# Four matmuls of ones, behind a wait, ahead of the last transposes of TensorE's program

## The chip, the cores and the metric

The kernel runs on the 8 cores of one Trainium2 chip, as one program with other inputs on each core. The metric is the device time of the slowest core in microseconds (us). The median of three runs before the change is 216.12 us. Cores do not talk to each other. Each core has TensorE (PE in the profile, PEld its weight loads), VectorE (DVE), ScalarE (ACT), GpSimd (POOL) and the queue SP that issues the transfers.

## The reference

Two transformer layers on `x` of (2, 1024, 256), all in float32. Cut to what matters:

```python
x = x + L0_xattn(layernorm(x), ctx, ...)      # block-local cross attention on 64 keys, 8 heads
x = x + L0_ffn(layernorm(x), W1, b1, W2, b2)  # 8 groups of tokens, each with its own weights, no activation
x = x + L1_xattn(layernorm(x), ctx, ctx, ...) # sigmoid attention, 16 heads of 16
x = x + L1_ffn(layernorm(x), ...)             # soft mixture: every token and 1024 slots

xn = rms_norm(x, gamma_x); se = rms_norm(slot_embeds, gamma_slot)
logits = einsum('bsd,etd->bset', xn, se)      # tokens x 1024 slots
slots = einsum('bsd,bset->betd', xn, softmax(logits, over tokens))
h = gelu(slots @ w1); processed = h @ w2
out = einsum('bnd,bsn->bsd', processed, softmax(logits, over slots))
```

## The kernel before

A core owns 256 tokens (one *group*) of one batch and computes the first three blocks for all four groups of that batch, since the mixture at the end needs all 1024 tokens; it writes only its own group. The numbers of groups run from 0 to 3 and the letters A, B, C, D name the four layer norms, D the one ahead of the mixture. Products are made in three matmuls of a high and a low part in `fp32r` (`split3`, lines 287 to 289), and each operand is split by ScalarE, which copies the high part, and VectorE, which subtracts it from the source to give the low part (line 603).

The order of everything is one long list of steps, `ORDER` from line 50. Each engine runs through the list and takes the steps that it knows, in the written order; semaphores join the engines. A step of the same name can stand for TensorE (`xT.D.3`) and, as `xT_out.D.3`, for ScalarE and VectorE. The steps near the change are:

- `stats`, `aggr`, `rstd`, `normed`: the layer norm of one group. VectorE's `normed.D.3` writes `lnD` (line 639) and counts `ln_readyD`.
- `xT.D.g`: TensorE waits for `lnD` of group g and for `xT_lod` of two turns before, since the results alternate between two PSUM banks; then four transposes (line 876). The turn of each `xT` step is its place in the table `XT_TURN`, made from the list; there are 16, and `xT.D.2` and `xT.D.3` are the last two, with turns 14 and 15.
- `xT_out.D.g`: ScalarE copies the high part `xTD_hi` (line 448), VectorE writes the low part `xTD_lo` (line 603) and counts `xT_lod`.
- `L_part.m.g`: the logits of 128 slots (tile m) and of the tokens of group g, six matmuls of 256 columns that need `xT_lod` of that group's turn. `L_part.0.3` is the first that needs group 3. Whole tiles follow as `L.m`, in matmuls of 512 columns.
- `warm`: at the start of the program, four matmuls of ones into bank 7 (line 915), six times.

The semaphore `xT_lod` counts low parts in VectorE's order, and there `normed.D.3` stands ahead of `xT_out.D.2`:

```python
val_out.3.1 normed.D.2 xT_out.D.1 L_part.1.0 normed_out.D.2 proj_out.3 proj.3 stats.D.3 aggr.D.3 normed.D.3 rstd.D.3
xT_out.D.2 L_part.0.1 xT.D.2 L_part.2.0 xT_out.D.3 normed_out.D.3 L_part.1.1 xT.D.3 L_out.0 L_out.1 L_out.2 L_part.0.2
```

Of the kernel before, what the change touches and what calls it, by code (L numbers as in the profile page):

```python
# [23 lines left out]
P = 128  # L24
# [46 lines left out]
val.2.1 aggr.D.1 normed_out.D.0 xT.D.0 query_out.3 val_out.2.1 xT_out.D.0 sig_out.3.0 rstd.D.2 normed.D.1 sig.3.0 proj_out.2  # L71
sig_out.3.1 stats.D.2 proj.2 sig.3.1 xT.D.1 aggr.D.2 L_part.0.0 val.3.0 sig_out.3.2 sig_out.3.3 normed_out.D.1 val.3.1
val_out.3.1 normed.D.2 xT_out.D.1 L_part.1.0 normed_out.D.2 proj_out.3 proj.3 stats.D.3 aggr.D.3 normed.D.3 rstd.D.3
xT_out.D.2 L_part.0.1 xT.D.2 L_part.2.0 xT_out.D.3 normed_out.D.3 L_part.1.1 xT.D.3 L_out.0 L_out.1 L_out.2 L_part.0.2
L_part.0.3 L_part.1.2 L_part.2.1 T_out.0 T_out.1 L_out.3 L_out.4 L_part.2.2 L_out.5 own_top.1 L_part.1.3 L_part.2.3 own_top.2
L.3 T.0 T_out.2 w1.0 S_out.0 T_out.3 own_top.3 w1.1 T.1 T_out.4 L.4 L.5 T.2 S.0 w1.2 T.3 L_out.6 L.6 T.4 T.5 T_out.5 S.1 L.7
own_top.4 T.6 S.2 w2.0 w1.3 own_top.5 L_out.7 own_top.6 T.7 S_out.1 hidden.0.0 T_out.6 slot_rec S_out.2 hidden.0.1 own_topT
# [11 lines left out]
XT_TURN = {s[1:]: n for n, s in enumerate(s for s in STEPS if s[0] == "xT")}  # L89
# [13 lines left out]
def build(nc, x, packed, wq0T, wk0, wv0, wo0, bo, fw, fb2, wkv1T, wqo1T, slot, slotT, w1, w2, out):  # L103
    es = ExitStack()
    with es:
# [3 lines left out]
        def place(name, cols, kb, dt=F32):  # L109
            return nc.alloc_sbuf_tensor_at(name, [P, cols], dt, offset=base + int(kb * KB))  # L110

        def sem(name):
            return es.enter_context(nc.semaphore(name))
# [4 lines left out]
        ones = place("ones", P, 11)  # L118
# [105 lines left out]
        bank = [psum[:, i * 512:(i + 1) * 512] for i in range(8)]  # L224
# [26 lines left out]
        xT_psum, xT_hid, xT_lod = sem("xT_psum"), sem("xT_hi_done"), sem("xT_lo_done")  # L251
# [607 lines left out]
        def _(pe_):  # L859
            mm = nc.tensor.matmul  # L860
# [41 lines left out]
            def project_ctx(b, w, done):  # L902

                for ct in range(4):
                    for k in range(KT):
                        last = mm(bank[b][:, ct * KEYS:(ct + 1) * KEYS], w[:, k * 512 + ct * P:k * 512 + (ct + 1) * P],  # L906
                                  hcT[:, k * KEYS:(k + 1) * KEYS], start=k == 0, stop=k == KT - 1, skip_group_check=True)
                last.then_inc(done, 1)

            def warm(turn):  # L910
# [3 lines left out]
                for _ in range(WARM_UP):  # L914
                    mm(bank[7][:, 0:P], ones[:, :], ones[:, :], start=True, stop=True, skip_group_check=True)  # L915

            def keys():
                pe_.wait_ge(hc_ready, 1)
                pe_.wait_ge(in_k0, 16)
                project_ctx(0, wk0s, k0_psum)  # L920
# [119 lines left out]
            def sig_(g, half):  # L1040

                pe_.wait_ge(q_lod, g + 1)
                if g == 0 and half == 0:
                    pe_.wait_ge(kc_lod, 1)
                    pe_.wait_ge(x_ready["B"], GROUPS)
                    pe_.wait_ge(vc_made, 1)
                else:
                    pe_.wait_ge(s_sig, 4 * g + 2 * half)
                for ct in range(KT):
                    for n, (keys, q) in enumerate(((kc_hi, q_lo), (kc_lo, q_hi), (kc_hi, q_hi))):  # L1050
                        for i in range(2):
                            rows = slice(PC * (2 * half + i), PC * (2 * half + i + 1))
                            last = mm(bank[6 + i][:, ct * GT:(ct + 1) * GT], keys[rows, ct * P:(ct + 1) * P],  # L1053
                                      q[g % 2][rows, ct * GT:(ct + 1) * GT], start=n == 0, stop=n == 2, skip_group_check=True)
                            if ct == KT - 1 and n == 2:
                                last.then_inc(s_psum, 1)
# [127 lines left out]
            def project(b):  # L1184
# [6 lines left out]
                for u in range(2):  # L1191
# [3 lines left out]
                    if b == 3:  # L1195
                        last.then_inc(y_psum, 1)

            steps = {"warm": warm, "keys": keys, "values": values, "heads_k": heads_k, "heads_v": heads_v, "xT": xT, "l1_keys": l1_keys, "l1_values": l1_values, "scores": scores, "probsT": probsT, "attend": attend,
                     "fuse": fuse, "ffn": ffn, "query": query, "sig": sig_, "val": val, "proj": proj, "L_part": L_part, "L": L, "T": weights_T, "S": slots, "hidden": hidden, "mix": mix, "own_topT": own_topT, "spread": spread, "own_sumT": own_sumT, "project": project}
            for name, *which in STEPS:  # L1200
                if name in steps:
# [66 lines left out]
```

## Time and profile before

| | us |
|---|---|
| median of 3 runs | 216.12 |
| lowest, highest | 215.83, 233.47 |
| the profiled execution | 215.93 |
| its span on the slowest core | 213.8 |
| spans of the 8 cores | 212.0 to 213.8 |

The span runs from a core's first to its last instruction; the profiled execution's time is somewhat longer than it. The clock in the views is the granted clock of TensorE, 1.00 for 2.4 GHz and 0.50 for 1.2 GHz, as a mean over the stretch. A timeline row has the start and the duration of an instruction, or of several equal ones (x4), then the engine, the line in the kernel, the operation, the tile written and those read, the sizes, and in brackets how long the engine was idle before it and who ended that. Matmuls are pipelined: one that lasts 0.28 us starts 0.12 us after the one before it, so the distance of the starts is what one of them costs. An f32 matmul that isn't split shows as two records, so x8 is four matmuls.

### The profile page before, as it was taken

Reading aid. Unit: us, or ns where it says so; the run is one execution under the profiler, and the core shown is the slowest. Engines: PE = TensorE matmul, PEld = TensorE weight load, DVE = VectorE, ACT = ScalarE, POOL = GpSimd, SP = SyncE. Lnnn points to the kernel's source line nnn. Section 1 sums busy time; section 2 is a strip of 40 time slices with the busy share of each in tenths; the row PEclk is TensorE's granted clock in tenths of the full one; section 3 lists DMA queues with packets and bytes.
Section 4 is the critical chain, followed back from the end, with each engine's and each line's share of the span. In section 5 each row is a group of like instructions: output and inputs, shape, how many; then the busy total and the mean of one; then the engine's idle time right before and its main releaser. Section 6 shows DMA issues by size and latency. Waiting matters only on the chain.

```text
span 213.8 us, 3934 instructions; the slowest of 8 cores (212.0 to 213.8 us)
## 1 busy us (share of the span) xinstructions
PE 206.0 (96%) x1576; PEld 185.4 (87%) x1576; DVE 130.1 (61%) x277; ACT 93.4 (44%) x165; POOL 41.3 (19%) x53
## 2 busy tenths in 40 slices
PE   8999999999899999899889999999999999999995
PEld 8997899899698789677779899999988998999994
DVE  0037878586996587675755484647589457722351
ACT  2003430417461755575245776563655552613140
POOL 5001703011460312133320000002000092300300
PEclk9999999999999999999979999999999999999999
DMA  5999778999000000600410000000000000000001
GB/s 140 286 328 351 266 197 262 316 343 342 21 5 0 3 0 2 199 0 3 135 61 0 3 0 0 3 0 0 0 3 2 0 3 2 0 0 3 0 0 49
DMA packets 4915, 17.78 MB, mean 83 GB/s; under 512 B 545, under 2 KB 929, under 8 KB 4386
## 3 DMA queue, kind: packets, MB, share of 16 engines
q1 hardware_dynamic: 4898, 17.54, 25.5%
q8 instruction: 12, 0.20, 0.4%
q14 instruction: 5, 0.04, 0.1%
HBM read 17.27 MB, written 0.26 MB: 82 GB/s over the span
## 4 chain that ended last, share of the span: by engine, by line
PE 91%; DVE 5%; issue 1%; ACT 1%; POOL 1%; DVEq 0%; POOLq 0%
PE psum L287 19%; PE psum L288 18%; PE psum L289 18%; PE psum L1006 13%; PE psum L915 4%; PE psum L876 4%; PE psum L1119 3%; PE psum L1053 3%; PE psum L906 2%; PE psum L1069 1%; DVE small L613 1%; DVE xs L652 1%; PE psum L890 1%; PE psum L934 1%; PE psum L947 1%
## 5 line engine op out<-in xcount | busy, mean ns | idle before, releaser
L1006 PE MATMUL psum<-w12r 128*128 128x256 f32 x128 | 30.3, 380 | 0.0
L1006 PEld LDWEIGHTS psum<-w12r 128*128 128x128 f32 x128 | 23.2, 190 | 2.7
L570 ACT ACTIVATE hf<-psum,small 128x512 f32<-128x512 f32 x16 | 10.9, 689 | 23.1 <-PE psum L289 21.3
L806 DVE CAST h_hi<-hf 128x512 fp32r<-128x512 f32 x16 | 7.3, 457 | 18.3 <-ACT hf L570 18.1
L287 PE MATMUL psum<-e_lo,xn_hi 128*128 128x256 f32 x64 | 18.3, 287 | 0.0
L289 PE MATMUL psum<-e2T_hi,h_hi 128*128 128x256 f32 x64 | 18.1, 283 | 0.0
L288 PE MATMUL psum<-e2T_hi,h_lo 128*128 128x256 f32 x64 | 18.1, 283 | 0.0
L289 PE MATMUL psum<-e_hi,xn_hi 128*128 128x256 f32 x64 | 18.1, 283 | 0.0
L288 PE MATMUL psum<-e_hi,xn_lo 128*128 128x256 f32 x64 | 18.1, 283 | 0.0
L287 PE MATMUL psum<-e2T_lo,h_hi 128*128 128x256 f32 x64 | 18.1, 283 | 0.0
L287 PE MATMUL psum<-xTD_lo,se_hi 128*128 128x256 f32 (+1 forms) x44 | 16.0, 363 | 0.5 <-DVE xTD_lo L603 0.5
L427 POOL TENSOR_TENSOR w_lo<-w_f,w_hi 128x512 fp32r<-128x512 f32 x4 | 6.3, 1563 | 52.1 <-ACT w_hi L448 52.1
L401 POOL TENSOR_TENSOR small<-small 128x2 f32<-128x2 f32 x16 | 11.8, 738 | 20.3 <-DVE small L630 19.3
L603 DVE TENSOR_TENSOR e_lo<-psum,e_hi 128x1024 fp32r<-128x1024 f32 x8 | 9.7, 1222 | 9.8 <-ACT e_hi L448 9.8
L540 ACT ACTIVATE ef<-psum,small 128x1024 f32<-128x1024 f32 x8 | 9.7, 1208 | 13.0 <-DVE small L780 13.0
L288 PE MATMUL psum<-xTD_hi,se_lo 128*128 128x256 f32 (+1 forms) x44 | 15.2, 346 | 0.0
L289 PE MATMUL psum<-xTD_hi,se_hi 128*128 128x256 f32 (+1 forms) x44 | 15.2, 346 | 0.0
L526 ACT ACTIVATE sig<-psum 128x512 f32<-128x512 f32 x16 | 8.8, 596 | 11.7 <-PE psum L1053 11.7
L399 POOL TENSOR_SCALAR small<-small 128x2 f32<-128x2 f32 x12 | 3.6, 301 | 51.1 <-DVE small L621 51.1
L603 DVE TENSOR_TENSOR h_lo<-hf,h_hi 128x512 fp32r<-128x512 f32 x16 | 13.0, 814 | 0.6
L287 PE MATMUL psum<-w_lo,slT_hi 128*128 128x512 f32 x32 | 13.0, 406 | 0.0
L288 PE MATMUL psum<-w_hi,slT_lo 128*128 128x512 f32 x32 | 12.5, 392 | 0.0
(200 smaller groups left out, 576.4 us busy)
## 6 DMA issues: line engine op xcount, KB each, us to landing
w12r<-in_fw SPq DMA_DIRECT2D x16, 512.0 KB, 13.5
w_f<-in_w SPq DMA_DIRECT2D x2, 1024.0 KB, 5.0
xs<-in_x SPq DMA_DIRECT2D x4, 256.0 KB, 13.0
slot_s<-in_slot SPq DMA_DIRECT2D x1, 1024.0 KB, 12.4
se_f<-in_slotT SPq DMA_DIRECT2D x1, 1024.0 KB, 18.8
wk0s<-in_wk SPq DMA_DIRECT2D x1, 512.0 KB, 7.9
wv0s<-in_wv SPq DMA_DIRECT2D x1, 512.0 KB, 8.8
wq0s<-in_wq0T SPq DMA_DIRECT2D x1, 512.0 KB, 11.5
```

What stands on the lines that cost most here:

```text
L287: nc.tensor.matmul(outp, lhs[0], rhs[1], start=start, stop=False, skip_group_check=True)
L288: nc.tensor.matmul(outp, lhs[1], rhs[0], start=False, stop=False, skip_group_check=True)
L289: return nc.tensor.matmul(outp, lhs[0], rhs[0], start=False, stop=stop, skip_group_check=True)
L401: g_.tensor_tensor(sc["rs" + ch], sc["ve" + ch], sc["mhalf"][:, 0:2], ALU.pow).then_inc(rs_ready[ch], 1)
L526: a_.activation(sig[j][:, :], bank[6 + j % 2], ACT.Sigmoid, scale=DH1 ** -0.5).then_inc(s_sig, 1)
L540: a_.activation(ef[m % 3][:, :], pair(("L", m)), ACT.Exp, bias=sc["ncol"][:, m:m + 1], scale=sc["rss"][:, m:m + 1], accum_out=sc["zcol"][: ...
L570: a_.activation(hf[half][:, :], bank[4 + half], ACT.Gelu, scale=sc["rcol"][:, m:m + 1]).then_inc(g_act, 1)
L603: v_.tensor_tensor(dst, src, f(hi), ALU.subtract).then_inc(done, 1)
L806: v_.tensor_copy(h_hi[m % 4][:, part], hf[half][:, :]).then_inc(g_hi, 1)
L876: last = nc.tensor.transpose(xT_bank(ch, g)[:, k * GT + u * P:k * GT + (u + 1) * P], lnx[ch][:, u * D + k * P:u * D + (k + 1) * P], ident)
L915: mm(bank[7][:, 0:P], ones[:, :], ones[:, :], start=True, stop=True, skip_group_check=True)
L1006: last = mm(bank[5][:, m * D:(m + 1) * D], w12r[g % WBUFS][:, w1c + m * P:w1c + (m + 1) * P], w12r[g % WBUFS][:, w2c:w2c + D], start=c == ...
```

## The change

A step `fill` is added for TensorE and put ahead of `xT.D.3`. It waits until `xT_lod` has reached 15 of 16, and then makes four matmuls of ones, of 128 columns, into the first 128 columns of bank 0, the bank of `xT.D.2`. Nothing reads them.

```diff
-xT_out.D.2 L_part.0.1 xT.D.2 L_part.2.0 xT_out.D.3 normed_out.D.3 L_part.1.1 xT.D.3 L_out.0 L_out.1 L_out.2 L_part.0.2
+xT_out.D.2 L_part.0.1 xT.D.2 L_part.2.0 xT_out.D.3 normed_out.D.3 L_part.1.1 fill xT.D.3 L_out.0 L_out.1 L_out.2 L_part.0.2
@@ -914,6 +914,12 @@
+            def fill():
+
+                pe_.wait_ge(xT_lod, len(XT_TURN) - 1)
+                for _ in range(4):
+                    mm(bank[(len(XT_TURN) - 2) % 2][:, 0:P], ones[:, :], ones[:, :], start=True, stop=True, skip_group_check=True)
+
@@ -1195,7 +1201,7 @@
-            steps = {"warm": warm, "keys": keys, ...
+            steps = {"warm": warm, "fill": fill, "keys": keys, ...
```

TensorE's program before, from the last matmul of `L_part.1.1` into `L_part.0.2` (`xT_lo_done` is `xT_lod`, `pack` holds the identity, L876 is a transpose):

```order
L289 MATMUL psum<-xTD_hi,se_hi 128x256
L876 MATMUL psum<-pack,lnD 128x128 [waits xT_lo_done,ln_readyD]
L876 MATMUL psum<-pack,lnD 128x128 x3
L287 MATMUL psum<-xTD_lo,se_hi 128x256 [waits c_lo_done,xT_lo_done]
L288 MATMUL psum<-xTD_hi,se_lo 128x256
```

And now:

```order
L289 MATMUL psum<-xTD_hi,se_hi 128x256
L921 MATMUL psum<-ones 128x128 [waits xT_lo_done]
L921 MATMUL psum<-ones 128x128 x3
L876 MATMUL psum<-pack,lnD 128x128 [waits xT_lo_done,ln_readyD]
L876 MATMUL psum<-pack,lnD 128x128 x3
L287 MATMUL psum<-xTD_lo,se_hi 128x256 [waits c_lo_done,xT_lo_done]
L288 MATMUL psum<-xTD_hi,se_lo 128x256
```

The four matmuls of ones and their wait stand ahead of the transposes; all else keeps its place.

VectorE's program in the same place, the same before and after (L628 and L630 belong to the layer norm's statistics of group 3):

```order
L628 TENSOR_SCALAR small<-small 128x2 [waits st_readyD]
L630 TENSOR_TENSOR small<-small 128x2 [waits fl_done]
L639 TENSOR_SCALAR lnD<-xs,small 128x256 [waits xT_psum,xn_lo_done,rs_readyD]
L639 TENSOR_SCALAR lnD<-xs,small 128x256
L603 TENSOR_TENSOR xTD_lo<-psum,xTD_hi 128x2x256 [waits xT_hi_done] x2
L776 TENSOR_REDUCE small<-psum 128x1 [waits l_psum]
```

Nothing moved here: the two low parts, of `xT.D.2` and of `xT.D.3`, come behind the last `lnD`.

## Rows read from the trace of the kernel before

**Rows 1.** The page: its head and the busy time of TensorE (us, share, instructions).

```profile
span 213.8 us, 3934 instructions; the slowest of 8 cores (212.0 to 213.8 us)
...
PE 206.0 (96%) x1576; PEld 185.4 (87%) x1576; DVE 130.1 (61%) x277; ACT 93.4 (44%) x165; POOL 41.3 (19%) x53
```

**Rows 2.** The cores: span and mean granted clock of each.

```profile
core 0: 213.8 us, clock 0.992
core 1: 212.9 us, clock 1.000
core 2: 212.6 us, clock 1.000
...
core 5: 213.8 us, clock 0.992
```

**Rows 3.** TensorE's waits: who, for whom, us in total, times, longest.

```profile
PE psum L876 <- DVE lnD L639: 1.3, 1, 1.3
...
PE psum L287 <- DVE xTD_lo L603: 0.5, 1, 0.5
```

**Rows 4.** Chain that ended last: start, us, what; core 0, then core 2.

```profile
211.04 0.13 PE psum L289
...
209.60 0.13 PE psum L289
```

**Rows 5.** Timeline, TensorE, core 0: start, us, operation, [idle before <-releaser].

```profile
104.12 0.60 PE L876 MATMUL psum<-pack,lnD 128*128 128x128 f32 x4
...
105.75 0.28 PE L288 MATMUL psum<-xTD_hi,se_lo 128*128 128x256 f32 x1
105.87 0.28 PE L289 MATMUL psum<-xTD_hi,se_hi 128*128 128x256 f32 x1
107.43 0.66 PE L876 MATMUL psum<-pack,lnD 128*128 128x128 f32 x4 [1.28 <-DVE lnD L639]
108.03 0.39 PE L287 MATMUL psum<-xTD_lo,se_hi 128*128 128x256 f32 x1
...
109.50 0.58 PE L287 MATMUL psum<-xTD_lo,se_hi 128*128 128x256 f32 x1 [0.49 <-DVE xTD_lo L603]
...
110.30 0.41 PE L287 MATMUL psum<-xTD_lo,se_hi 128*128 128x256 f32 x1
110.52 0.41 PE L288 MATMUL psum<-xTD_hi,se_lo 128*128 128x256 f32 x1
```

**Rows 6.** Timeline, core 2, TensorE and its weight loads.

```profile
108.06 0.19 PEld L287 LDWEIGHTS psum<-xTD_lo,se_hi 128*128 128x128 f32 x1 [0.18 <-DVE xTD_lo L603]
...
109.53 0.38 PE L287 MATMUL psum<-xTD_lo,se_hi 128*128 128x256 f32 x1 [0.49 <-DVE xTD_lo L603]
```

**Rows 7.** Chain that ended last, core 0: ScalarE's copy behind the transposes.

```profile
108.12 0.61 ACT xTD_hi L448
```

**Rows 8.** Stretches, core 0: us, busy us by engine, PEclk, DMA share, GB/s.

```profile
108.00:110.00 2.00, 1.51 (x9) 1.28 (x9) 0.69 (x1) 1.86 (x3) 0.69 (x1) 0.86 0.00 0
110.00:112.00 2.00, 2.00 (x11) 2.00 (x10) 0.82 (x1) 0.54 (x1) 0.58 (x1) 0.50 0.00 0
112.00:114.00 2.00, 2.00 (x15) 2.00 (x15) 0.57 (x2) 1.29 (x3) 0.00 (x0) 0.79 0.00 0
```

**Rows 9.** The same view of core 5, one stretch.

```profile
110.00:112.00 2.00, 2.00 (x12) 2.00 (x10) 0.83 (x1) 0.52 (x1) 0.57 (x1) 0.50 0.00 0
```

**Rows 10.** Timeline, VectorE, core 0: the two low parts.

```profile
107.29 0.68 DVE L603 TENSOR_TENSOR xTD_lo<-psum,xTD_hi 128x512 fp32r<-128x512 f32 x1
108.75 0.69 DVE L603 TENSOR_TENSOR xTD_lo<-psum,xTD_hi 128x512 fp32r<-128x512 f32 x1 [0.78 <-ACT xTD_hi L448]
```

**Rows 11.** Chain that ended last, core 0: matmuls of ones, two records to each.

```profile
0.98 6.71 PE psum L915 x32
...
9.42 0.89 PE psum L915 x8
...
13.83 0.95 PE psum L915 x8
```

More of the change, by code:

```diff
@@ L1196, in project @@
                         last.then_inc(y_psum, 1)
-            steps = {"warm": warm, "keys": keys, "values": values, "heads_k": heads_k, "heads_v": heads_v, "xT": xT, "l1_keys": l1_keys, "l1_values": l1_values, "scores": scores, "probsT": probsT, "attend": attend,
+            steps = {"warm": warm, "fill": fill, "keys": keys, "values": values, "heads_k": heads_k, "heads_v": heads_v, "xT": xT, "l1_keys": l1_keys, "l1_values": l1_values, "scores": scores, "probsT": probsT, "attend": attend,
                      "fuse": fuse, "ffn": ffn, "query": query, "sig": sig_, "val": val, "proj": proj, "L_part": L_part, "L": L, "T": weights_T, "S": slots, "hidden": hidden, "mix": mix, "own_topT": own_topT, "spread": spread, "own_sumT": own_sumT, "project": project}
```

## The prediction

> **What bounds the kernel now.** I read the cores first. The profiled run is 215.93 us; its slowest core spans 213.8 us, so 2.13 us lie outside the span. TensorE is busy for 206.0 us of it [rows 1]. Cores 0 and 5 are the slowest and the only ones whose granted clock is not 1.000; core 1 is the slowest of the others with 212.9 us, and core 2 has 212.6 us [rows 2].
>
> The waits of TensorE say where it can still be helped or hurt. The one ahead of the last transposes is 1.3 us, the last one of all 0.5 us [rows 3], and the second stands at 109.5 us. The list has no wait of TensorE after that one: what is late there is late at the end. The difference of the chains of two cores tells the same: core 0's last matmul piece is at 211.04 us and core 2's at 209.60, 1.44 us apart [rows 4], although core 0 was 0.03 us ahead at 109.50 against 109.53 [rows 5, 6]. Of what was lost there, nothing came back in 100 us.
>
> Then the stretch itself. On core 0 the matmuls of `L_part.1.1` stop with one that starts at 105.87 us; TensorE idles 1.28 us until the normalised tile `lnD` is there; the transposes `xT.D.3` start at 107.43 and are followed without idle time by `L_part.0.2` at 108.03; then it idles 0.49 us and starts `L_part.0.3` at 109.50 [rows 5]. What lies between the transposes and that start is a chain of three: transposes 0.66, ScalarE's copy 0.61, VectorE's low part 0.69 us, and the steps from one to the next [rows 5, 7, 10]. `L_part.0.2` runs beside it and costs nothing.
>
> The granted clock falls there. Core 0 has 0.86 in the 2 us from 108, 0.50 from 110 and 0.79 from 112, core 5 has 0.50 in the same place [rows 8, 9]: the lower level, 1.2 GHz, from about 109.44 us (0.14 x 2 us / 0.5 = 0.56 us before 110) to about 112.85. Neighbouring matmuls start 0.22 us apart there, against 0.12 at 105.75 us [rows 5]. The price is the 1.44 us above and the 0.03 us that core 0 was ahead, 1.47 us. Before the fall TensorE had worked little since 106.15 us. Core 2 has the same schedule to 0.03 us and its clock did not fall, so the schedule makes the fall possible and something else picks the core.
>
> **The change.** It removes nothing. It adds four f32 matmuls of 128 columns and one wait, and moves no other instruction; no DMA, no work for VectorE, ScalarE or GpSimd.
>
> *The wait.* The fill asks for 15 finished low parts, that is, for the one of `xT.D.2`. VectorE's program has that low part behind `normed.D.3`, which makes `lnD` for the last transposes. So the fill waits for something later than what the transposes wait for. The low part starts at 107.29 and takes 0.68 us, ready at 107.97 [rows 10]; from the end of the other low part to TensorE's start it is 109.50 - 109.44 = 0.06 us [rows 5, 10]. The fill can start at 108.03 us. Core 2 confirms that date: its weight load for `L_part.0.2`, which waits for the same 15, is released by that low part at 108.06 [rows 6]. So the fill does not lie in the idle 1.28 us at all; the idle stretch grows from 1.28 to 1.28 + 0.60 = 1.88 us.
>
> *The four matmuls.* Eight records, four matmuls, of ones take 0.89 us in one place and 0.95 in another; at the start of the program 32 records took 6.71, or 1.68 for four, at the slower pace [rows 11]. I take 0.89, the nearest: same operation and shape, TensorE already in work at the full rate. The ends are 0.89 and 1.68.
>
> *What is behind it.* TensorE's queue holds everything behind the wait: the transposes, now at 108.03 + 0.89 = 108.92 instead of 107.43, 1.49 us later. Transposes behind running work took 0.60 us and those behind the idle time 0.66 [rows 5], so 0.06 goes back: 1.43 us. The copy, the low part and `L_part.0.3` wait for the transposes one after the other and move by the same 1.43, to 110.93 us. `L_part.0.2`, six matmuls, is still covered by that chain (0.61 + 0.69 us against 6 x 0.12). ScalarE's copy of `lnD`, its table load and GpSimd's low part of it are behind the same transposes, move equally and delay nobody more than TensorE itself.
>
> The Trainium skill (TensorE: Matmul & The Clock Gate, section Back-to-back issue gap) has a table in which a 128-column matmul at the full rate takes 134 cycles, some 56 ns. By that the fill would be 4 x 0.056 = 0.22 us and the time 0.67 us less than my sum, 216.7 us. The row has 0.22 us for each of these f32 matmuls, and the row decides.
>
> *The clock.* What the fill can give back is at most the 1.47 us of a core that falls. The work in the thin stretch grows by 0.89 us and the stretch by 1.43, so I see no strong reason for the fall to go or to become frequent. The slowest core decides, and eight cores draw.
>
> *Sum.* 213.8 + 1.43 = 215.23 us of span, plus 2.13 outside: 217.36, so 217.4 us. The profiled run lies 0.19 us under the median of 216.12 and 0.10 over the lowest of the runs; I leave that out. Against the median the forecast is +0.6%.
>
> **Rivals.**
> - *Delay, clock held everywhere.* The fill's work keeps the clock up on all cores. Then the slowest is core 1: 212.9 + 1.43 + 2.13 = 216.5 us. For it: the fall is on two of eight cores only, so little may tip it. Against it: the idle stretch gets longer, not shorter. The skill (the same page, section What's actually happening) says that the clock follows how busy TensorE was recently, that activity releases the throttle; read that way the added work is a gain, and this case is what it gives here.
> - *Clock falls earlier.* With 1.88 us idle the fall comes before the fill. Four matmuls take 1.68 instead of 0.89, the transposes some 0.35 more: 212.9 + 1.43 + 0.79 + 0.35 = 215.5, and 217.6 us in all, since the rest of the slow time lies under the chain of copies. Practically my forecast.
> - *Fall lasts twice as long, or strikes twice.* 213.8 + 1.43 + 1.47 = 216.7, 218.8 us. Nothing in the trace shows a second one; the longer idle time is all that speaks for it.
> - *Not slower.* The wait is over before the idle stretch, and the four matmuls fit into it: 0.89 against 1.28 us. The transposes stay at 107.43. With a fallen clock that is 215.9 us, without one 212.9 + 2.13 = 215.0. It decides if the low part of `xT.D.2` were done by 107.43 - 0.89 = 106.54 us. Rows 10 have it finished at 107.97, and VectorE takes its instructions in the written order, so this is nearly excluded.
>
> **How the numbers follow.** Delay with a fallen clock on the slowest core 0.55; delay with the clock held 0.27; fall earlier 0.06; doubled fall 0.08; not slower 0.04. The likeliest gives 217.4. From 216.3 to 218.3 us the range takes in the first three (0.88, less what medians scatter, 0.3 us between the lowest run and the median, and a fill of 0.95), and leaves out the doubled fall and the not slower case. A measurement here tells about 2% from no change, 211.8 to 220.4 us: only more than a doubled fall comes over it, 0.02; nothing reaches the other side, 0.01; within it 0.97.
>
> **What would show it.** In the profile after: idle time of about 1.9 us ahead of the ones, released by VectorE's `xTD_lo` and not by `lnD`; four matmuls of ones in about 0.9 us; transposes at about 108.9 and `L_part.0.3` at about 110.9; on undisturbed cores spans of 213.4 to 214.3 us (212.0 to 212.9 before, plus 1.43). The number of cores with a clock under 1.000 tells the first two cases apart. The forecast is wrong if the ones start before 107.43 us, if the transposes do not move by their end, or if waits after 111 us appear that take the delay up.

## The result: slower by 0.84%

| | before | after |
|---|---|---|
| median of 22 runs, us | 217.88 | 218.29 |
| lowest | 215.83 | 217.29 |
| the profiled execution | 215.93 | 217.29 |
| spans of the 8 cores in it | 212.0 to 213.8 | 213.6 to 215.2 |

The ratio is 1.0084, 95% interval 1.0061 to 1.0107, that is +1.3 to +2.3 us. The median before holds disturbed runs, in which a core shows a lower clock for long, and the one after none; the ratio leaves them out, so it is the figure to go by. With 218.29 us after, it puts the kernel before at 218.29 / 1.0084 = 216.5 us.

The cores after, against [rows 2]:

```profile
core 0: 214.4 us, clock 0.992
core 1: 215.0 us, clock 0.998
core 2: 214.0 us, clock 0.999
...
core 5: 215.2 us, clock 0.988
core 6: 214.8 us, clock 0.994
core 7: 214.8 us, clock 0.988
```

TensorE's waits after, on the slowest core (5), against [rows 3]:

```profile
PE psum L921 <- DVE xTD_lo L603: 1.9, 1, 1.9
```

The wait for `lnD` is gone from the list and one for the low part `xTD_lo` has come, 1.9 us instead of 1.3. The stretch on core 2, whose clock held, in the timeline after, against [rows 5, 6, 10]:

```profile
107.18 0.68 DVE L603 TENSOR_TENSOR xTD_lo<-psum,xTD_hi 128x512 fp32r<-128x512 f32 x1
...
107.92 1.16 PE L921 MATMUL psum<-ones 128*128 128x128 f32 x8 [1.88 <-DVE xTD_lo L603]
...
108.91 0.60 PE L876 MATMUL psum<-pack,lnD 128*128 128x128 f32 x4
...
110.92 0.38 PE L287 MATMUL psum<-xTD_lo,se_hi 128*128 128x256 f32 x1 [0.70 <-DVE xTD_lo L603]
```

The low part ends at 107.86 and releases the ones 0.06 us later, behind 1.88 us of idle time. The transposes start 0.99 us behind the ones.

To weigh the whole on one core, without the scatter of what comes before the stretch, take the distance from the last matmul of `proj.3` to TensorE's last matmul. Core 2, timeline of TensorE, first before and then after:

```profile
103.31 0.28 PE L289 MATMUL psum<-wqo_hi,o_hi 128*128 128x256 f32 x1
...
209.44 0.28 PE L289 MATMUL psum<-w_hi,u_hi 128*128 128x256 f32 x1
```

```profile
103.17 0.28 PE L289 MATMUL psum<-wqo_hi,o_hi 128*128 128x256 f32 x1
...
210.83 0.28 PE L289 MATMUL psum<-w_hi,u_hi 128*128 128x256 f32 x1
```

106.13 us before, 107.66 after: +1.53 us. I call this the *distance*. On cores with full clock it repeats within 0.07 us in every kernel below. Core 5 after, whose clock fell, has 108.57 us (103.66 to 212.23), 0.9 more.

The stretches of core 5 after, against [rows 8, 9]:

```profile
106.00:108.00 2.00, 0.53 (x5) 0.32 (x3) 1.15 (x5) 0.00 (x0) 0.70 (x1) 1.00 0.92 332
108.00:110.00 2.00, 1.59 (x11) 1.59 (x12) 0.35 (x1) 0.00 (x0) 0.00 (x0) 0.83 0.44 184
110.00:112.00 2.00, 1.87 (x10) 1.57 (x8) 0.69 (x1) 1.41 (x3) 0.23 (x1) 0.50 0.00 0
```

The clock (0.83 from 108, 0.50 from 110) now falls while the ones and the transposes run, about 0.9 us after the ones have started. On core 7 it falls about 1.3 us after their start. Three of eight cores (0, 5, 7) fall here, two did before. In this profile cores 4 to 7 also show a clock of 0.81 between 54 and 58 us, far ahead of the stretch; that is why core 6 has a mean of 0.994 without a fall here, and the distance leaves it out.

### The profile page after: what moved, and what is told of

Read it like the earlier page. It is cut to its first block, busy times and chain, and to the rows that moved or that the text cites. A ratio compares the mean times of both kernels' runs of the same rounds, so it can differ in the third digit from the quotient of the medians.

```text
span 215.2 us, 3950 instructions; the slowest of 8 cores (213.6 to 215.2 us)
## 1 busy us (share of the span) xinstructions
PE 207.3 (96%) x1584; PEld 186.5 (87%) x1584; DVE 130.2 (61%) x277; ACT 93.4 (43%) x165; POOL 41.1 (19%) x53
## 4 chain that ended last, share of the span: by engine, by line
PE 80%; DMA 7%; DVE 5%; SPq 2%; issue 1%; ACT 1%; POOL 1%; DVEq 0%
PE psum L287 19%; PE psum L289 18%; PE psum L288 18%; PE psum L1012 11%; DMA w12r<-in_fw 7%; PE psum L876 4%; PE psum L1125 3%; PE psum L1059 3%; PE psum L1075 1%; DVE small L613 1%; DVE xs L652 1%; DVE lnC L639 1%; PE psum L890 1%; POOL small L401 1%; DVE xTD_lo L603 1%
```

## The experiments

Three things could make the loss: the longer wait, the four matmuls, and more falls of the clock. Two series of four kernels ran on one chip, each against the kernel before. A *fall* is a core whose mean clock in a run is 0.995 or less; falls are counted over all cores of the runs that the ratio uses, wherever in the kernel they lie. The cores of one run may not be independent, so small differences of these counts say little. The edits of the first four and of the one with ones and then the wait are shown against the change, the other two against the kernel before.

| kernel | ratio (95%) | distance at full clock | mean span at full clock | falls |
|---|---|---|---|---|
| before, first series | 1 | 106.13 | 212.61 | 24 of 152 |
| before, second series | 1 | 106.13 | 212.60 | 45 of 208 |
| wait only | 1.0116 (1.0068 to 1.0165) | 106.74 | 213.17 | 36 of 48 |
| ones into the other bank | 0.9979 (0.9952 to 1.0007) | 106.13 | 212.70 | 0 of 88 |
| eight ones | 1.0124 (1.0087 to 1.0160) | 108.58 | 215.09 | 31 of 48 |
| low part first, and the change | 0.9989 (0.9964 to 1.0015) | 106.14 | 212.69 | 0 of 80 |
| the change again | 1.0073 (1.0033 to 1.0113) | 107.68 | 214.39 | 33 of 80 |
| low part first, no ones | 1.0000 (0.9962 to 1.0037) | 106.14 | 212.67 | 18 of 80 |
| ones, then the wait | 1.0039 (0.9998 to 1.0080) | 106.74 | 213.27 | 7 of 88 |
| real work in the idle times | 0.9922 (0.9890 to 0.9954) | 104.75 | 211.26 | 2 of 80 |

**Wait only.** The wait without the matmuls:

```diff
                 pe_.wait_ge(xT_lod, len(XT_TURN) - 1)
-                for _ in range(4):
-                    mm(bank[(len(XT_TURN) - 2) % 2][:, 0:P], ones[:, :], ones[:, :], ...)
```

> The change's wait without its four matmuls. Theory A (place: everything behind the wait moves to the end undiminished): TensorE's idle time ahead of the last transposes is 1.88 us, transposes 0.60 us later than before, time +0.6 us (+0.3%), of which a more frequent fall of the clock could make +1.0. Rival B (the matmuls alone cost, the wait is covered): +0.0 us. Rival C (clock: the loss is that more cores lose the full clock because the idle stretch is longer): three or more of eight cores under 0.995 at 107 to 114 us and nearly the whole +1.8 us without any matmul.

The distance grew by 0.61 us, as theory A has it, but the time rose by 2.5 us (interval 1.5 to 3.6), as much as with the change or more: three of four cores fall, four to seven of the eight in each of its six runs, against none to four in the 19 before. The mean span over all cores rose by 1.45 us (212.87 to 214.32), 0.84 more than the delay. In its profile seven of eight fell; two of them, cores 4 and 7, for about twice as long as the others. The cores, and core 4's stretches:

```profile
core 3: 213.9 us, clock 1.000
core 4: 215.4 us, clock 0.983
...
core 7: 215.3 us, clock 0.983
```

```profile
108.00:110.00 2.00, 1.31 (x11) 1.09 (x11) 0.69 (x1) 1.42 (x3) 0.24 (x1) 0.77 0.00 0
110.00:112.00 2.00, 2.00 (x9) 2.00 (x10) 0.37 (x1) 0.98 (x1) 1.03 (x1) 0.50 0.00 0
112.00:114.00 2.00, 2.00 (x12) 2.00 (x11) 1.01 (x2) 0.85 (x1) 0.00 (x0) 0.50 0.00 0
114.00:116.00 2.00, 2.00 (x11) 2.00 (x11) 0.00 (x0) 0.81 (x3) 0.00 (x0) 0.52 0.00 0
```

Core 4 has the lower level for some 6.8 us (2 us x (0.23 + 0.50 + 0.50 + 0.48) / 0.5), against 3.4 on core 0 before [rows 8], and a distance of 109.34 us, 2.6 over its 106.74. Delay and clock both cost, so rival C, the clock, holds beside A. The doubled fall, a rival of the prediction, exists.

**Ones into the other bank.** The low part of `xT.D.2` is not waited for, since the ones go where the transposes will write anyway:

```diff
-                pe_.wait_ge(xT_lod, len(XT_TURN) - 1)
+                pe_.wait_ge(xT_lod, len(XT_TURN) - 2)
                 for _ in range(4):
-                    mm(bank[(len(XT_TURN) - 2) % 2][:, 0:P], ...)
+                    mm(bank[(len(XT_TURN) - 1) % 2][:, 0:P], ...)
```

> The same four matmuls, but into the bank of the last transposes and behind the wait for 14 low parts instead of 15, which is long met. Theory A: they start at once behind L_part.1.1, about 0.12 us after its last, take 0.9 to 1.0 us and end 0.2 to 0.3 us before lnD is there; the last transposes start 1.4 to 1.5 us after L_part.1.1 as before, spans of cores at full clock unchanged. Time 0.0 us if the clock falls as before, and as much as -1.0 us (-0.4%) if the filled idle time holds it on all cores. Rival C (it is the number of f32 matmuls of ones that costs, wherever they stand): +0.9 us.

TensorE on core 2:

```profile
107.22 0.28 PE L289 MATMUL psum<-xTD_hi,se_hi 128*128 128x256 f32 x1
107.34 1.06 PE L921 MATMUL psum<-ones 128*128 128x128 f32 x8
108.78 0.66 PE L876 MATMUL psum<-pack,lnD 128*128 128x128 f32 x4 [0.39 <-DVE lnD L639]
```

The ones follow the last matmul 0.12 us later, and 0.39 us of idle time is left. The distance is the old 106.13 us, and no core fell in 11 runs. The cost of the change is the place, not the work. The ratio 0.9979 is not told from 1: fewer falls are worth little here, as the section on the prediction says.

**Eight ones** instead of four, behind the change's wait:

```diff
-                for _ in range(4):
+                for _ in range(8):
```

> The change with eight matmuls of ones instead of four. Theory A: each costs 0.22 us at full clock, transposes another 0.89 us later, time +0.85 to +0.9 us over the change, that is +2.6 us (+1.2%) over the kernel before. Rival (more work in the thin stretch holds the clock, gain up to 1.4 us on the slowest core): +1.2 to +1.6 us over the kernel before, no more than the change itself, with no core falling at 107 to 114 us.

TensorE on core 0 (clock held) and core 7 (clock fallen):

```profile
108.00 2.05 PE L921 MATMUL psum<-ones 128*128 128x128 f32 x16 [1.88 <-DVE xTD_lo L603]
109.89 0.60 PE L876 MATMUL psum<-pack,lnD 128*128 128x128 f32 x4
```

```profile
108.00 3.20 PE L921 MATMUL psum<-ones 128*128 128x128 f32 x16 [1.88 <-DVE xTD_lo L603]
111.00 1.06 PE L876 MATMUL psum<-pack,lnD 128*128 128x128 f32 x4
```

1.89 us for eight at full clock, 3.00 where it falls under way. The distance is 0.91 us over the change's, so each further one costs 0.23 us. More work behind the idle time does not prevent the fall: 31 of 48 against 33 of 80 with four. The rival is out.

**Low part first, and the change.** VectorE writes the low part of `xT.D.2` in the gap ahead of `normed.D.3`:

```diff
-... stats.D.3 aggr.D.3 normed.D.3 rstd.D.3
-xT_out.D.2 L_part.0.1 ...
+... stats.D.3 aggr.D.3 xT_out.D.2 normed.D.3 rstd.D.3
+L_part.0.1 ...
```

> The change, with VectorE's low part of xT.D.2 written ahead of normed.D.3 instead of behind it, where VectorE was idle for 0.82 us. Theory A: the low part (0.68 us) ends at about 106.55 us, the fill starts some 0.5 us behind L_part.1.1 and ends at about 107.6, the transposes move by 0.1 to 0.2 us, and time is +0.1 to +0.2 us over the kernel before, with the same four matmuls and the same wait; -0.8 if the clock then holds on all cores. Rival (fill costs wherever it waits): +1.4 us.

VectorE and TensorE on core 2:

```profile
105.88 0.69 DVE L603 TENSOR_TENSOR xTD_lo<-psum,xTD_hi 128x512 fp32r<-128x512 f32 x1
...
106.62 1.16 PE L921 MATMUL psum<-ones 128*128 128x128 f32 x8 [0.34 <-DVE xTD_lo L603]
106.78 0.74 DVE L639 TENSOR_SCALAR lnD<-xs,small 128x256 f32<-128x256 f32 x2 [0.21 <-POOL small L401]
...
107.62 0.61 PE L876 MATMUL psum<-pack,lnD 128*128 128x128 f32 x4
```

The same wait and the same ones cost 0.01 us of distance here, and no core fell. The whole of the loss hung on the order of two of VectorE's instructions.

**The change again**, on the chip of the others, for the counts.

> The change once more, on the chip that it shares with the other kernels of this call. Delay theory (only the 1.5 us, the clock falls on as many cores as before): spans of cores at full clock 212.6 + 1.55 = 214.1 to 214.2 us, some 16% of the cores with one fall as in the runs of the kernel before, time +1.5 us (+0.7%). Delay and clock: the same spans at full clock, but 35% or more of the cores with a fall, fallen cores 0.6 to 1.4 us longer, time +1.8 to +2.3 us.

The distance is 107.68 us, and falls come on 33 of 80 cores against 45 of 208, so they are more frequent, as the second theory has it. What they cost is another matter. A fall costs about 1.45 us of distance in the kernel before and 0.9 in the change, so they make 0.22 x 1.45 = 0.31 us of the mean core before and 0.41 x 0.9 = 0.37 now: an estimate of 0.06 us more. The mean span over all cores, fallen or not, went from 213.00 to 214.72, +1.72 us, against 1.55 of distance. The time, +1.6 us (0.7 to 2.4), does not tell the two theories apart: the delay carries nearly all of the loss, and a part of the clock in it is not shown.

**Low part first, no ones:**

```diff
-... stats.D.3 aggr.D.3 normed.D.3 rstd.D.3
-xT_out.D.2 L_part.0.1 ...
+... stats.D.3 aggr.D.3 xT_out.D.2 normed.D.3 rstd.D.3
+L_part.0.1 ...
```

> The kernel before with the low part of xT.D.2 ahead of normed.D.3 in VectorE's order, without any matmul of ones. If the ones were what kept the clock up in the kernel with that order and the fill: falls on about 16% of the cores as before (12 to 20 of 100), idle time ahead of the last transposes 1.28 us, time +0.0 us. If the order of VectorE did it: no fall on any core, as in that kernel.

Time, distance and falls (18 of 80, idle time 1.28 us) are those of the kernel before. So it was the ones in the idle time that kept the clock in the kernel with both.

**Ones, then the wait:**

```diff
             def fill():
+                pe_.wait_ge(xT_lod, len(XT_TURN) - 2)
+                for _ in range(4):
+                    mm(bank[(len(XT_TURN) - 1) % 2][:, 0:P], ...)
                 pe_.wait_ge(xT_lod, len(XT_TURN) - 1)
-                for _ in range(4):
-                    mm(bank[(len(XT_TURN) - 2) % 2][:, 0:P], ...)
```

> Four matmuls of ones into the bank of the last transposes at once behind L_part.1.1, and behind them the change's wait for 15 low parts. Delay theory: TensorE idles about 1.0 us behind the ones until the low part of xT.D.2, the transposes move by 0.60 us as with the wait alone, spans at full clock 213.2 us. Clock: the ones stand in the idle time, so few cores fall (under 16%, against 36 of 48 with the wait alone), time +0.6 us (+0.3%) where the wait alone had +2.5. If the falls come from the delay itself, not from the length of idle time: over half of the cores fall and the time is as with the wait alone.

TensorE on core 4, and two of core 2's waits with its stretches from 22 us:

```profile
105.79 1.06 PE L921 MATMUL psum<-ones 128*128 128x128 f32 x8
107.82 0.66 PE L876 MATMUL psum<-pack,lnD 128*128 128x128 f32 x4 [0.98 <-DVE xTD_lo L603]
```

```profile
PE psum L1013 <- DMA w12r<-in_fw: 1.3, 1, 1.3
PE psum L876 <- DVE xTD_lo L603: 1.0, 1, 1.0
```

```profile
22.00:24.00 2.00, 0.67 (x3) 0.56 (x3) 1.83 (x6) 0.00 (x0) 0.66 (x2) 0.82 1.02 374
24.00:26.00 2.00, 2.00 (x6) 1.64 (x5) 2.00 (x6) 1.06 (x1) 0.77 (x2) 0.50 1.00 345
26.00:28.00 2.00, 2.00 (x11) 1.68 (x10) 0.62 (x4) 0.55 (x2) 2.00 (x2) 0.83 0.97 385
```

The delay is that of the wait alone, 0.61 us, and the falls all but go: 7 of 88 against 36 of 48. The two in its profile, on cores 2 and 5, are not in our stretch but at 22 to 28 us, behind a late piece of weights. So the delay as such does not make the falls; the idle time does, 1.88 us with the wait alone and 0.98 here. Whether its longest piece or its sum counts is not told apart.

**Real work in the idle times**, the version that the others point to:

```diff
-... aggr.D.3 normed.D.3 rstd.D.3
-xT_out.D.2 ... L_part.1.1 xT.D.3 L_out.0 L_out.1 L_out.2 L_part.0.2
-L_part.0.3 L_part.1.2 L_part.2.1 T_out.0 T_out.1 L_out.3 L_out.4 L_part.2.2 L_out.5
+... aggr.D.3 xT_out.D.2 normed.D.3 rstd.D.3
+... L_part.1.1 L_part.2.1 L_part.0.2 xT.D.3 L_out.0 L_out.1 L_out.2
+L_part.1.2 L_part.2.2 L_part.0.3 T_out.0 T_out.1 L_out.3 L_out.4 L_out.5
```

> No matmul of ones: the idle times are given to the kernel's own matmuls. The low part of xT.D.2 goes ahead of normed.D.3 on VectorE, L_part.2.1 and L_part.0.2 ahead of the last transposes on TensorE, L_part.1.2 and L_part.2.2 between them and L_part.0.3. Expected: both idle times, 1.28 and 0.49 us, all but go, no core falls, spans at full clock 212.6 - 1.6 = 211.0 us, time -1.6 to -2.0 us (-0.8%) against the kernel before. Rival (the later start of the logits' first tiles costs VectorE and ScalarE what TensorE gains): -0.5 us or less.

TensorE on core 2, and one of its waits:

```profile
107.82 0.28 PE L289 MATMUL psum<-xTD_hi,se_hi 128*128 128x256 f32 x1
107.95 0.66 PE L876 MATMUL psum<-pack,lnD 128*128 128x128 f32 x4
```

```profile
PE psum L287 <- ACT own_l L542: 0.4, 1, 0.4
```

The transposes follow 0.13 us behind the last real matmul; both idle times are gone. The distance falls by 1.38 us, not by 1.6: 0.4 us comes back as a new wait of TensorE for ScalarE's `own_l`, what the rival meant, at a quarter of its size. With 0.9922 of the time (0.9890 to 0.9954) it beats the kernel before and the change.

## Why the prediction was right or wrong

The path of the delay came out as written: a longer wait, four matmuls behind it, and nothing that takes them up. Three steps failed: the base that the sum starts from (0.54 us too low), the start of the ones behind idle time, a term put at nothing (0.10 us), and the frequency of the falls.

**The wait: right.** Idle time 1.88 us, released by `xTD_lo`, as written. The wait alone adds 0.61 us to the distance where the prediction has 0.60.

**The four matmuls: a cost put at nothing.** I took 0.89 us from a row where ones ran behind other work, and that rate holds: the second four of the kernel with eight took 1.89 - 0.99 = 0.90. But the change's ones stand behind idle time and took 0.99. The matmuls behind other work have a record of 1.06 us (ones into the other bank), those behind idle time one of 1.16 (the change). The prediction gave 0.06 us back to the transposes, since they no longer stand behind idle time, and left out that the ones now do, at 0.10. The sum at full clock was 1.43 us; it is 0.60 + 0.99 - 0.06 = 1.53 on core 2, and 1.53 to 1.57 over the cores of both profiles of the change. By the Trainium skill's figure for a matmul of 128 columns (TensorE: Matmul & The Clock Gate, section Back-to-back issue gap), 134 cycles or some 56 ns, the fill would have been 0.22 us by estimate. The trace does not agree for these f32 matmuls: 0.99 us, over four times that.

**What moves behind it: right.** All that moved at full clock stayed to the end.

**The clock: how often it falls was wrong, what that costs less so.** I wrote that I saw "no strong reason for the fall to go or to become frequent". The falls went from 45 of 208 to 33 of 80, and with the wait alone they are 36 of 48: the 0.60 us that the idle time grew makes them frequent. Whether the ones behind it take back a part is not shown; in the 22 runs of the result 97 of 176 cores are at 0.993 or less, a bound that leaves out most of those with the 0.81 at 54 us alone. In the change's profile a fall costs 0.8 to 0.9 us, not 1.47: core 2 with full clock idles 0.70 us ahead of `L_part.0.3`, and the fallen cores do not idle there, so a part of the slow time lies under the chain of copies. The rival with the earlier fall had that step, but it has the fall ahead of the ones, and in the two profiles of the change it comes 0.5 to 1.3 us after their start. The Trainium skill (the same page, section What's actually happening) says that activity releases the throttle. The runs agree where the activity stands in the idle time (0 of 88, 0 of 80). The reading of it in the prediction's first rival, by which the added work is a gain, does not hold for work behind the idle time (31 of 48): there the clock falls while the ones run.

**Which core is the slowest: wrong.** From one profile I took the slowest core to be a fallen one at 213.8 us and all others to lie under 212.9. Over 45 runs of the kernel before in the two series, the slowest core had fallen in 30; in 15 it had full clock and spans of 213.0 to 215.0 us, and the median of the slowest spans is 214.4. In the profiles what varies there is the time at which a core comes to the stretch: `proj.3` starts its last matmul between 102.7 and 103.8 us in the profile before, and at up to 106.3 in others. With one profile to each kernel, that this made those 15 slowest cores is likely and not shown. Hence perhaps also that a kernel without falls gains 0.2%, not told from zero, against the 0.4% that I thought possible.

**The base, and what can be told: wrong.** I added 1.43 us to the 215.93 us of the profiled run and got 217.4. The median of 22 runs after is 218.29, inside 216.3 to 218.3 by 0.01 us and 0.93 over the sum. Of these 0.93 us, 0.54 are the base (216.47 by the ratio, not 215.93), and 0.10 the start of the ones. The other 0.29 stay open: the falls make 0.06 by the estimate above, and the interval of the ratio is 0.5 us to either side. That the range held is luck: it was built on a base that was too low. The median before over all 22 runs is 217.88, and against that my figure would even read as a gain. As a difference, forecast +0.6%, measured +0.84%, the low end of its interval +0.61%. I also took 2% as what a measurement can tell and gave 0.97 to no change; the interval of 22 runs a side is 0.23% to either side, and the change is slower.

**The rivals.** Held clock everywhere: it is what the change does only if its ones stand in the idle time. Double fall: seen with the wait alone on cores 4 and 7. Not slower: it needs the low part by 106.54 us; the low part put first ends at 106.57 on core 2 and gives the same distance as before, the mechanism nearly as I had priced it, in another kernel.

## What to carry to other kernels

A filler that is to occupy idle time must wait only for what is ready before that time begins: read its semaphore in the order of the engine that counts it, and choose the bank accordingly. A filler with the wrong wait costs its wait, its own time, and lengthens the very idle time that it should fill. If the idle time can be given to the kernel's own work by changing the order, that is worth more than any filler (-0.8% against -0.2% that could not be told from zero).

## What the runs showed of the hardware

- At 1.28 us of idle time ahead of the transposes the clock fell on about one core in five (24 of 152, 45 of 208, 18 of 80, counted over the whole kernel), at 1.88 us on three of four (36 of 48) with the wait alone. All these kernels have one schedule for all cores; what picks the core was not tried.
- Four f32 matmuls of ones inside the idle time took the falls away (0 of 88, 0 of 80); behind it they did not (33 of 80 with four, 31 of 48 with eight).
- A fall in this stretch cost 1.36 to 1.47 us of distance in the kernel before and the one with the low part first, 0.8 to 0.9 us in the change, 0.8 to 1.5 on five cores with the wait alone, and 2.5 to 2.6 us on its two others, whose lower level lasted about twice as long. Why it lasted twice there stays open.
- Four f32 matmuls of 128 columns took 0.89 to 0.90 us behind running work and 0.99 behind idle time, both at full clock.
